# Another order of ScalarE's work in the edge stage of a GNN and mixture-of-experts kernel

## The diff under test

In ScalarE's list of the edge stage, `one_hots_t` is split in `distances` and the Relu, `attention` in `gate_of_pair` and `factors`, and the order in a half step becomes: gate, rounding (even pairs) or Relu (odd pairs), factors, silu of dkv, distances (even pairs). The other engines are as before.

```diff
-                def one_hots_t(half, g):
+                def distances(half, g):
                     act.wait_ge(rel_landed[g], 16 * half + 16)
                     act.sem_inc(gate_act, 1)
                     group_done(act, onehot_t_made, *((half - 1, GROUPS - 1) if g == 0 else (half, g - 1)))
                     act.sem_inc(gate_act, 1)
                     act.activation(distance, rel_in[:, g, :], ACT.Abs, bias=neg_part[:, 0:1]).then_inc(turned[g], 1)
+
+                def one_hots_t(half, g):
                     done(act, q_made, (None, half - 1, 2 * g + 1))
...
-                def attention(at):
+                def gate_of_pair(at):
                     h, half, p = at
                     if exists(half):
                         done(act, logit_made, at)
...
                         act.activation(gated[:, p % 3, :], logit[:, p % 3, :], ACT.Silu).then_inc(logit_silu[p % 3], 1)
+
+                def factors(at):
+                    h, half, p = at
+                    if exists(half):
                         done(act, logit_silu, at)
                         act.sem_inc(gate_act, 1)
                         done(act, onehot_made, before(h, half, p, 3))
...
                 def half_step(h, half):
                     for p in range(PAIRS):
-                        attention(before(h, half, p, 4))
-                        silu(before(h, half, p, 2))
+                        gate_of_pair(before(h, half, p, 4))
                         if p % 2 == 0:
                             round_edges(half, p // 2)
                         else:
                             one_hots_t(half, p // 2)
+                        factors(before(h, half, p, 4))
+                        silu(before(h, half, p, 2))
+                        if p % 2 == 0:
+                            distances(half, p // 2)
 
                 def drain(h, half):
                     for lag in (4, 3, 2, 1):
-                        attention(before(h, half, 0, lag))
+                        gate_of_pair(before(h, half, 0, lag))
+                        factors(before(h, half, 0, lag))
                         if lag > 2:
                             silu(before(h, half, 0, lag - 2))
```

## The computation

```python
q, k, v = x_norm @ Wq.T + bq, x_norm @ Wk.T + bk, x_norm @ Wv.T + bv
dk = silu(edge_attr @ Wdk.T + bdk)
dv = silu(edge_attr @ Wdv.T + bdv)
attn = jnp.sum(q[dst] * k[src] * dk, axis=1)
attn = silu(attn) * _cosine_cutoff(edge_weight)
msg = v[src] * dv * attn[:, None]
agg = segment_sum(msg, dst)          # then out = agg @ Wo.T + bo, x + out, and the experts
```

## Baseline

| what | value |
|---|---|
| median of 3 runs | 2357.04 us (2354.9 to 2358.2) |
| profiled execution: time, span | 2355.12 us, 2353.4 us |
| busy: PE, DVE, ACT, POOL | 89%, 77%, 65%, 55% of the span |
| silu of dkv, L1078 ACT | x432, mean 1002 ns |
| factor, L1094 ACT | x864, mean 287 ns |
| rounding, L1057 ACT (500 to 1300 us) | mean 397 ns |
| distances and Relu, L1065 and L1070 ACT (500 to 1300 us) | mean 701 and 632 ns |
| kv times dkv, L1210 DVE | x432, mean 1213 ns |
| one-hot, L1225 DVE | x864, mean 349 ns |
| rest of edges, L1215 DVE (500 to 1300 us) | mean 422 ns |

### One profiled run, no edit

One profiled execution on the slowest core, in us unless ns is written; L12 is line 12 of the kernel. 1 busy time (PEld: TensorE's weight loads), 2 busy tenths in 40 slices (PEclk: granted clock), 3 DMA queues, 4 the chain that ended last, 5 costly groups with the idle time before them and its releaser, 6 DMA issues. The chain is left out here.

```text
span 2353.4 us, 58960 instructions
## 1 busy us (share of the span) xinstructions
PE 2086.7 (89%) x13709; PEld 1664.4 (71%) x13710; DVE 1816.8 (77%) x5089; ACT 1521.1 (65%) x3457; POOL 1287.0 (55%) x1272
## 2 busy tenths in 40 slices
PE   2786799999999999999999998785399999999998
PEld 1675466666666666666666665674399999999998
DVE  7566799999999999999999998676256656656654
ACT  0344688888888888888888886465254444554454
POOL 0454566666666666666666665266524524524422
PEclk6898899999999999999999999886699999999999
DMA  4554787878878777887888876654323233233222
GB/s 132 106 161 118 203 238 228 243 233 238 235 236 236 236 237 234 236 234 236 235 237 235 238 231 177 198 174 141 120 47 76 62 58 75 60 61 75 38 44 45
DMA packets 282771, 391.30 MB, mean 166 GB/s; under 512 B 74487, under 2 KB 212231, under 8 KB 282593
## 3 DMA queue, kind: packets, MB, share of 16 engines
q0 software_dynamic: 93216, 267.31, 40.0%
q1 hardware_dynamic: 182448, 117.02, 17.9%
q10 hardware_dynamic: 7056, 6.43, 0.9%
HBM read 333.89 MB, written 57.74 MB: 166 GB/s over the span
## 5 line engine op out<-in xcount | busy, mean ns | idle before, releaser
L1039 POOL DMA_INDIRECT kv_in<-kv_table,src_i x864 | 823.8, 953 | 399.7 <-issue 285.0
L1210 DVE TENSOR_TENSOR kv_in<-kv_in,dkv 128x1024 f32<-128x1024 f32 x432 | 524.1, 1213 | 0.2 <-issue 0.2
L1167 PE MATMUL agg_ps<-kv_in,onehot 128*128 128x256 f32 x1728 | 447.5, 381 | 1.3 <-DVE onehot L1225 1.2
L1078 ACT ACTIVATE dkv<-dkv 128x1024 f32<-128x1024 f32 x432 | 432.8, 1002 | 0.3 <-PE dkv L1127 0.3
L1889 POOL DMA_INDIRECT out_x<-weighed,row_i x106 | 164.6, 1553 | 404.1 <-DVEq L2071 373.9
L1997 ACT ACTIVATE h_ps<-h_ps,b_cols 128x256 f32<-128x256 f32 x424 | 171.7, 446 | 302.2 <-PE h_ps L1949 302.2
L1235 DVE CUSTOM_DVE_ANT_0 kv_in<-kv_in,q_ps 128x256 f32<-128x256 f32 x864 | 325.5, 413 | 0.2 <-DVE kv_in L1210 0.2
L1167 PEld LDWEIGHTS agg_ps<-kv_in,onehot 128*128 128x128 f32 x1728 | 297.3, 189 | 31.5 <-issue 2.3
L1225 DVE TENSOR_SCALAR onehot<-iota_free,meta_in,factor 128x128 f32<-128x128 f32 x864 | 262.3, 349 | 49.6 <-ACT factor L1094 45.1
L1151 PEld LDWEIGHTS q_ps<-q_hi,onehot_t 128*128 128x128 f32 x864 | 161.9, 187 | 179.8 <-issue 179.8
L1151 PE MATMUL q_ps<-q_hi,onehot_t 128*128 x864 | 268.1, 333 | 17.5 <-issue 16.7
(11 more groups left out here) (315 smaller groups left out, 4490.3 us busy)
## 6 DMA issues: line engine op xcount, KB each, us to landing
rel_in<-rel_rows SPq DMA_DIRECT2D x216, 128.0 KB
ea_in<-in_edge_attr_t SPq DMA_DIRECT2D x864, 32.0 KB
xs<-slot_x SPq DMA_DIRECT2D x55, 272.0 KB
kv_in<-kv_table,src_i POOLq DMA_INDIRECT x864
kv_table<-kv_out SPq DMA_DIRECT2D x49, 256.0 KB
w_raw<-in_w POOLq DMA_DIRECT2D x12, 1024.0 KB
agg<-in_x SPq DMA_DIRECT2D x7, 896.0 KB, 10.3
res_table<-agg ACTq DMA_DIRECT2D x49, 128.0 KB, 1.8
```

The lines of the kernel that those rows point to most:

```text
L1039: pool.indirect_dma_start(kv_in[:, u, :], None, kv_table, bass.IndirectOffsetOnAxis(ap=src_i[:, h, u:u + 1], axis=0)) \
L1078: act.activation(dkv[:, p % 3, :, :], dkv[:, p % 3, :, :], ACT.Silu).then_inc(dkv_silu[p % 3], 1)
L1167: mm = pe.matmul(agg_ps[:, ds(slot, D)], onehot[:, p % 3, k, :], kv_in[:, 2 * p + k, D:2 * D], start=False, stop=(p == PAIRS - 1 and k == 1))
L1210: dve.tensor_tensor(kv, kv, dkv[:, p % 3, :, :], ALU.mult).then_inc(kv_made[p % 3], 1)
```

## Expected

VectorE's work plus its factor wait set the pace, then TensorE binds almost at once; its stalls before q, 10.2 of 800 us, make 1.3% of 1,200 us, about 15 us; taking 14 gave 2343 us, range 2334 to 2356.

## Measured

Run time stayed within half a per cent, up by 0.25%.

The changed kernel takes 2359.99 us (median of 20 runs, 2357.83 to 2367.05), the kernel before 2354.56 us (median of 20). The ratio is 1.0025, 95% interval 1.0018 to 1.0032: slower by a quarter of a per cent. The profiled execution took 2362.22 us, its span is 2360.5 us.

What follows compares the result with a forecast made beforehand.

Steps and rivals of the forecast that it cites:

- What bounds the stage: Edge stage, about 1,200 us: VectorE's work plus its factor wait sets the pace; without most of that wait TensorE binds.
- The forecast of 15 us to win: Edge stage: TensorE's stalls before the q product, 10.2 of 800 us, are all that can be won, about 15 us.
- the silu could come 0.3 us later: ScalarE's silu in the edge stage: it comes 0.3 us later, with about 0.6 us to spare.
- The step that failed: ScalarE's even pairs: logit to factor end takes about 1.1 us, as long as VectorE's product of 1.2 us.
- most of the 0.6 us should go: VectorE's wait for ScalarE's factor before the one-hot, about 0.6 us in each of 48 half steps, should mostly vanish.
- one late gate for all of them: Even pairs on ScalarE: the gate starts late behind the one-hots' Relu, and VectorE's one-hot starts 0.32 us late.
- room for other work: ScalarE between gate and factor: 56.5 us of 800 idle, where rounding (0.40 us) or Relu (0.63 us) is put.
- the 1.3 us forecast: Odd pairs on ScalarE: the factor ends 1.3 us after the logit, with the rest of the edges (0.35 us) as extra time.
- The forecast's way to a slower kernel: Factor and silu arrive about 0.1 us later for each of 432 pairs, up to 40 us: 2372 us; slower 0.08.

## Review

### Why the prediction was wrong

I forecast 2343 us; the kernel took 2360 us. Main cause: the rounding of the even pairs, with the three semaphore waits that belong to it, was put between ScalarE's gate (the silu of a pair's logits) and the factor that needs it. There those waits are no longer hidden behind a long silu. With rounding and Relu back behind the silu, and only the distances left moved, the kernel took 2340.4 us; with the rounding between as well 2356.3 us; with both between 2360.0 us; with both between but the rounding's waits ahead of the gate 2346.9 us. So the change is a gain of 14.6 us (the moved distances) and a loss of 15.9 us (rounding) and 3.7 us (Relu), each give or take some 3 us, and 13 of the 19.6 us lost hang on where three semaphore waits stand.

- What bounds the stage: right. VectorE's work plus its wait for the factor set the pace, and with that wait gone the stage was bound by TensorE. The kernel with the distances alone moved had no listed wait of VectorE for the factor in 800 us (29.7 us before), and VectorE waited 23.6 us for TensorE instead. The forecast of 15 us to win, from TensorE's stops before q, fits the 14.6 us of that kernel. That the silu could come 0.3 us later held too: no wait of VectorE for it is listed in the changed kernel.
- The step that failed: "From a logit, the even factor should end after about 0.12 + 0.15 + 0.33 + 0.48 = 1.1 us." The term that was mis-sized is the 0.15 us from the gate to the rounding. It measured 0.29 us, and 0.35 us in the two of a loop round's six even pairs in which a register operation is added; the factor started 0.61 to 0.72 us after the gate and ended 1.20 to 1.35 us after the logit, 1.27 in the mean, where it had ended at 1.29 us before the change. So "most of the 0.6 us should go" failed: VectorE's wait was 21.5 us of 800 instead of 29.7. I had read the pitch of ScalarE's operations from places where its semaphore instructions, 86 ns each, ran under a 1 us silu. When they were put ahead of the gate, in the same order of operations, the factor followed the gate after 0.42 us, VectorE's wait fell to 0.2 us and the kernel took 2346.9 us.
- The target was a little off as well. I held 1.1 us to be early enough, by the length of VectorE's product. From its starts, VectorE wants the even factor at 1.02 us; the 1.1 us of the sum would have been 0.06 us late in each even pair.
- Another slip: I took one late gate for all of them. Of six even pairs in a loop round (two half steps, twelve pairs), four had gates 0.52 to 0.57 us after the logit, but the two after an addition to agg had theirs after 0.12 us. There nothing was to be won, and the factor came 0.25 and 0.23 us later: VectorE's stretches over those one-hots grew by 0.20 and 0.30 us. That is what the other four together won back (0.50 us). The kernel before with the rounding alone put between took 2370.8 us, 15.8 us more, and lost it at these two pairs.
- The idle 56.5 us of 800 between gate and factor, which I called room for other work, were only the gate's own latency of 0.4 us, which the factor has to wait for. Work fits there only if gate to factor stays at 0.4 us. In the fast kernel (2340.4 us) 50.7 us of this idle time remained.
- The odd factor ended 1.34 to 1.39 us after the logit, near the 1.3 us forecast. But I had given it until about 1.48 us, for the rest of the edges, and VectorE wants it at 1.35 us. So the Relu wasn't free. It cost 3.7 us by the medians, and 3.2 us by the rounds of the traces; about two thirds of that are one-hots that start straight behind a late odd factor.
- The forecast's way to a slower kernel (chance 0.08) had the right mechanism: factors later than VectorE wants them. Its size was not right, 0.1 us at every pair beyond the waits of before and 2372 us. Three of the six even factors came 0.12 to 0.24 us earlier than before, one hardly moved, and two came later, so nearly everything cancelled.

What stays open: about 3 of the 6 us between the kernel with the waits ahead (2346.9 us) and the fast one (2340.4 us), and why the first rounds of the traces differ in length.

### What to carry to other kernels

To fill the wait between two dependent small operations, count the whole filler: its semaphore and register instructions take issue time that the busy columns don't show, and they were free here only while the engine had long work ahead of them. Put the filler's waits ahead of the first operation, or leave the gap empty when the engine isn't the one that sets the pace. And split a change in its parts before judging it: this one held a gain of about 0.5% and a loss of about 0.8%.

Read late and prompt instances of a wait apart, pair by pair. A mean hides that a reordering helps the late ones and harms those that sit where the slack is smallest. And a list of waits can miss what costs: hundredths of a microsecond at every pair don't show in it, but they do in the starts, set against the earliest start that the engine manages anywhere.

### What the runs showed of the hardware

- On ScalarE consecutive semaphore instructions start 86 ns apart, though each is recorded as 17 ns. After a gate of 0.20 us that had waited for its input, three of them set the start of the next operation to 0.29 us, three and a register operation to 0.35 us; with none it was 0.11 us.
- An operation of 0.40 us put between two dependent ones of ScalarE added nothing when its waits were already served: gate to factor was 0.40 to 0.42 us with the rounding between, and 0.40 to 0.41 us without. The exception is the jump of ScalarE's loop, with 0.58 and 0.49 us.
- The profile's idle columns can move against the time. TensorE's listed idle before q and dkv fell from 17.6 us (10.2 + 7.4) to 15.8 us (6.1 + 9.7) of 800, and the kernel was slower; the number of products done in 200 us, 1160 against 1156, had the right sign.
